# Segmented search for the nearest rows, even spread of first attention maxima, and four mask row buffers

**Trace summary.** How to read it: one execution, slowest core, us unless ns; L and a number is a source line. 1 busy time by engine, 2 the same in 40 slices (tenths; PEclk the granted TensorE clock), 3 DMA queues, 4 the chain that set the end, 5 groups by cost and what they waited for, 6 DMA issues and landing times.

```text
span 3100.7 us, 42461 instructions
## 1 busy us (share of the span) xinstructions
PE 2762.3 (89%) x15717; PEld 1352.3 (44%) x15717; DVE 1896.8 (61%) x3808; ACT 1025.2 (33%) x1207; POOL 883.1 (28%) x1234
## 2 busy tenths in 40 slices
PE   4567897999689687999999999999999999999998
PEld 4455443222134342444545444444454444444444
DVE  7898726899934558768686868686842324430022
ACT  3344301444300064454545454545466011110000
POOL 2000000000047500566656566656576000000000
PEclk7688998999889899999999999999999999999999
DMA  9899993000089520211111111111211897979797
GB/s 347 329 389 386 373 394 154 0 0 0 27 339 406 230 112 38 75 56 71 65 55 66 55 65 55 66 69 52 86 59 66 329 390 301 389 308 386 304 402 295
DMA packets 69222, 588.37 MB, mean 190 GB/s; under 512 B 7456, under 2 KB 15648, under 8 KB 38992
## 3 DMA queue, kind: packets, MB, share of 16 engines
q1 hardware_dynamic: 51200, 505.43, 41.5%
q10 hardware_dynamic: 12944, 71.31, 6.1%
q0 software_dynamic: 4928, 9.61, 1.0%
HBM read 509.78 MB, written 76.55 MB: 189 GB/s over the span
## 4 chain that ended last, share of the span: by engine, by line
PE 57%; DVE 15%; issue 12%; DMA 9%; POOL 5%; ACT 2%; DVEq 0%; POOLq 0%; ACTq 0%
PE PS L671 9%; PE PS L672 8%; PE PS L673 8%; DVE near L1520 7%; PE PS L960 6%; DMA adjT_tiles<-tiles 5%; PE PS L873 5%; PE PS L938 5%; PE PS L942 4%; POOL adj_rows L620 3%; PE PS L974 3%; DMA adj_rows<-in_adj_dram 2%; PE PS L664 2%; PE PS L855 2%; DVE tiles L1511 2%
## 5 line engine op out<-in xcount | busy, mean ns | idle before, releaser
L1520 DVE CUSTOM_DVE_ANT_0 near<-PS,tiles 128x512 bf16<-128x512 f32 x1024 | 670.1, 687 | 194.9 <-PE PS L873 191.9
L643 POOL TENSOR_TENSOR work<-work 128x256 f32<-128x256 f32 x512 | 364.7, 749 | 388.3 <-PE PS L960 364.2
L643 POOL TENSOR_TENSOR maskb<-maskb 128x256 f32<-128x256 f32 x504 | 366.5, 764 | 204.9 <-PE PS L960 191.3
L873 PE MATMUL PS<-R,qst 128*128 128x512 f16 x1024 | 355.7, 388 | 73.0 <-DVE rs_part L1520 67.3
L671 PE MATMUL PS<-tiles,XA 128*128 128x512 f16 x976 | 376.1, 385 | 36.7 <-issue 26.4
L938 PE MATMUL PS<-qst,R 128*128 128x256 f16 x2048 | 397.0, 276 | 2.8 <-ACT work L1168 1.6
L942 PE MATMUL PS<-identb,tiles 128*128 128x256 bf16 x2048 | 396.6, 276 | 0.0
L1168 ACT ACTIVATE work<-PS,zero 128x1024 f32<-128x1024 f32 x256 | 279.4, 1114 | 290.7 <-PE PS L942 289.9
L672 PE MATMUL PS<-tiles,XA 128*128 128x512 f16 x976 | 375.2, 384 | 0.0
L673 PE MATMUL PS<-tiles,XA 128*128 128x512 f16 x976 | 374.2, 383 | 0.0
L1168 ACT ACTIVATE maskb<-PS,zero 128x1024 f32<-128x1024 f32 x256 | 279.4, 1114 | 274.2 <-PE PS L942 272.9
(11 more groups left out here) (228 smaller groups left out, 3739.3 us busy)
## 6 DMA issues: line engine op xcount, KB each, us to landing
tiles<-adjT_tiles SPq DMA_DIRECT2D x168, 2048.0 KB, 9.9
tiles<-in_adj_dram SPq DMA_DIRECT2D x32, 2048.0 KB, 10.4
adjT_tiles<-tiles ACTq DMA_DIRECT2D x32, 2048.0 KB, 7.5
adj_rows<-in_adj_dram SPq DMA_DIRECT2D x30, 2048.0 KB, 7.7
maskb<-in_adj_dram SPq DMA_DIRECT2D x2, 2048.0 KB, 11.1
R<-adjT_tiles SPq DMA_DIRECT2D x2, 2048.0 KB, 10.7
query_chunks<-work SPq DMA_DIRECT2D x6, 512.0 KB, 2.6
qst<-query_chunks SPq DMA_DIRECT2D x6, 512.0 KB, 3.3
```

The lines of the kernel that those rows point to most:

```text
L643: pool.tensor_tensor(even[:, pr, part], even[:, pr, part], odd[:, pr, part], ALU.add).then_inc(paired, 1)
L873: pe.matmul(ring_slot("score", c, qb, h, t), qst[:, q % 2, h, qb * P:(qb + 1) * P], kst[:, h, t * CH:(t + 1) * CH], start=True, stop=True) ...
L1520: dve.tensor_tensor_reduce(out=junk[:, n % 2, :], in0=bank(n % 2), in1=mask_of(b)[:, t * CH:(t + 1) * CH], scale=1.0, scalar=-3.0e38, op0= ...
```

**Starting point.**

| what | value |
|---|---|
| median of 3 runs | 3098.47 us |
| profiled execution: time, span | 3102.47 us, 3100.7 us |
| TensorE busy | 2762.3 us (89%) |
| VectorE busy | 1896.8 us (61%) |
| GpSimd busy | 883.1 us (28%) |
| DMA | 588.37 MB, mean 190 GB/s |

**Computes.**

```python
def _lap_mul(A, x):
    d = 1.0 / jnp.sqrt(jnp.sum(A, axis=-1))
    return d[:, None] * (A @ (d[:, None] * x))
...
    # layer 0, k = 4
    z = _lap_mul(A, x) @ W1 + b1
    z = jax.nn.leaky_relu(z, negative_slope=0.1)
    sq = jnp.sum(z * z, axis=-1)
    d2 = sq[:, None] + sq[None, :] - 2.0 * (z @ z.T)
    d2 = jnp.maximum(d2, 0.0)
    S = jnp.sqrt(d2 + 1e-10)
    S = jnp.exp(-S / (2.0 * sigma))
    order = jnp.argsort(-S, axis=-1)
    ranks = jnp.argsort(order, axis=-1)
    S = jnp.where(ranks < k, S, 0.0)
    A2 = S + A
    out = _lap_mul(A2, x) @ W2 + b2
...
    # layer 1: attention of 4 heads of 32, masked where adj == 0
    attn = jnp.einsum('nhc,mhc->hnm', q, k) / np.float32(np.sqrt(C))
    neg = jnp.where(mask[None], -jnp.inf, attn)
    m = jnp.max(neg, axis=-1, keepdims=True)
```

**Patch.** The search first reduces a key row to 64 maxima of segments of 64 columns, takes the four best segments, fetches them again by indirect DMA from a copy of the key row stored in device memory (four rings), and runs MAX8 and FIND_INDEX8 over the 256 fetched columns, two blocks later. Weights, degrees, scaled rows and table are made by quarters of eight blocks inside the loop. The fourth matmul of a key group becomes four matmuls of three rows each in different row strips of TensorE, ahead of the others. The gather takes its indices straight from the list. Maxima are 16 units in every stage j from 1 on; masks 0 to 3 have a row buffer each, and mask 0 is made before the last epilogue of the second product. Gate and blend pieces of the attention stand at other units, and the first turn of the projection is moved into the end of the second product.

```diff
+KROWS = 4
+SEG = 64
+NSEG = N // SEG
+LAG = 2
...
-BLEND_AT = 18
+GATE_UNITS = {1 + 4 * part: part for part in range(BPC + 1)}
+BLEND_UNITS = {31 + 8 * part: part for part in range(BLEND_PARTS)}
...
 def first_units(j):
-    units = [(qb, h, j - 1) for qb in range(2) for h in range(HEADS)] if 1 <= j else []
-    if 4 <= j < KT:
-        units += [(qb, h, t) for t in range(2 * (j - 4), min(2 * (j - 4) + 2, KT - 1))
-                  for qb in range(2, BPC) for h in range(HEADS)]
-    if j == KT:
-        units += [(qb, h, KT - 1) for qb in range(2, BPC) for h in range(HEADS)]
-    return units
+    return [(qb, h, j - 1) for qb in range(BPC) for h in range(HEADS)] if j >= 1 else []
...
+        cand = work[:, 0:KROWS * K_NEAR * SEG].rearrange("p (s n c) -> p s n c", s=KROWS, n=K_NEAR)
+        segmax = work[:, 2 * CH:2 * CH + 2 * NSEG].rearrange("p (s g) -> p s g", s=2)
...
-        key_rows = [tiles[:, 2, :], tiles[:, 3, :]]
+        key_rows = [tiles[:, i, :] for i in range(KROWS)]
...
-        row_bufs = [adj_rows[:, :], maskb[:, :, :].rearrange("p s n -> p (s n)").bitcast(f32)]
+        row_bufs = [maskb[:, :, :].rearrange("p s n -> p (s n)").bitcast(f32), tiles[:, 2, :], adj_rows[:, :],
+                    tiles[:, 3, :]]
...
+            def store_key_row(b):
+                s = b % KROWS
+                sp.wait_ge(keys_copied, (b + 1) * NG)
+                if b >= KROWS:
+                    sp.wait_ge(cand_in[s], 16 * K_NEAR * (b // KROWS))
+                sp.dma_start(krow_d[s].rearrange("(p g) c -> p (g c)", g=NSEG), key_rows[s]).then_inc(krows_out[s], 16)
+            for b in range(NB):
+                store_key_row(b)
             for q in range(TQ):
-                slot_free(K_AGG2, 0, q)
-                if q >= 2:
-                    sp.wait_ge(near_found, NB)
+                sp.wait_ge(krows_out[q], 16 * (NB // KROWS))
+                sp.wait_ge(rows_listed, NB - KROWS + q + 1)
...
+            def fetch_segments(b):
+                s = b % KROWS
+                pool.wait_ge(rows_listed, b + 1)
+                pool.wait_ge(krows_out[s], 16 * (b // KROWS + 1))
+                if b >= KROWS:
+                    pool.wait_ge(near_found, b - KROWS + 1)
+                for n in range(K_NEAR):
+                    pool.indirect_dma_start(
+                        out=cand[:, s, n, :], out_offset=None, in_=krow_d[s][:, :],
+                        in_offset=bass.IndirectOffsetOnAxis(ap=seg_row[:, s, n:n + 1], axis=0),
+                    ).then_inc(cand_in[s], 16)
+            for b in range(NB):
+                fetch_segments(b)
+            pool.wait_ge(table_out, 16 * TQ)
+            def gather(b):
+                s = b % BPC
+                if b >= BPC:
+                    pool.wait_ge(u_ready, b - BPC + 1)
                 for n in range(K_NEAR):
                     pool.indirect_dma_start(
                         out=gat[:, s, n, :], out_offset=None, in_=gtab[:, :],
-                        in_offset=bass.IndirectOffsetOnAxis(ap=idx_st[:, s, n:n + 1], axis=0),
+                        in_offset=bass.IndirectOffsetOnAxis(
+                            ap=near_idx[:, b * K_NEAR + n:b * K_NEAR + n + 1], axis=0),
                     ).then_inc(rows_gathered[s], 16)
-            for s in range(BPC):
-                gather(s, s)
-            with pool.Fori(1, NCH) as i:
-                for s in range(BPC):
-                    b = i * BPC + s
-                    pool.wait_ge(u_ready, b - 3)
-                    pool.wait_ge(rows_gathered[s], i * (16 * K_NEAR))
-                    gather(b, s)
+            for b in range(NB):
+                gather(b)
...
             def keys(b, first):
                 z_hi, z_lo = (part[:, ds(b * P, P)] for part in zT)
-                for g in range(NG):
+                for half in range(2):
                     if not first:
-                        pe.wait_ge(keys_copied, b * NG + (g + 1 - NG))
-                    for h in range(GRP // CH):
-                        o = g * GRP + h * CH
+                        pe.wait_ge(keys_copied, b * NG + (2 * half + 2 - NG))
+                    for r in range(4):
+                        o, strip = (4 * half + r) * CH, slice(C * r, C * r + JD)
+                        pe.matmul(PS[:, o:o + CH], ones3[strip, :], sq3[strip, o:o + CH], start=True, stop=False,
+                                  skip_group_check=True, tile_position=(C * r, 0))
+                    for r in range(4):
+                        o = (4 * half + r) * CH
                         hi, lo = (part[:, o:o + CH] for part in zT)
-                        pe.matmul(PS[:, o:o + CH], z_hi, hi, start=True, stop=False)
-                        pe.matmul(PS[:, o:o + CH], z_hi, lo, start=False, stop=False)
-                        pe.matmul(PS[:, o:o + CH], z_lo, hi, start=False, stop=False)
-                        ins = pe.matmul(PS[:, o:o + CH], ones3[:, :], sq3[:, o:o + CH], start=False,
-                                        stop=True)
-                    ins.then_inc(keys_ready, 1)
+                        pe.matmul(PS[:, o:o + CH], z_hi, hi, start=False, stop=False, skip_group_check=True)
+                        pe.matmul(PS[:, o:o + CH], z_hi, lo, start=False, stop=False, skip_group_check=True)
+                        ins = pe.matmul(PS[:, o:o + CH], z_lo, hi, start=False, stop=True, skip_group_check=True)
+                        if r % 2 == 1:
+                            ins.then_inc(keys_ready, 1)
...
+            for b in range(NB):
+                keys(b)
+                for q in range(TQ - 1):
+                    if b == BPQ * q + 12:
+                        weights_near(q)
+                    if b == BPQ * q + 14:
+                        root_near(q)
+                    if b == BPQ * q + 17:
+                        store_table(q)
+            store_table(TQ - 2)
+            weights_near(TQ - 1)
+            root_near(TQ - 1)
+            store_table(TQ - 1)
...
                     chain.leave(NCH // 2 - 1)
+                    make_mask(0)
                     epilogue(NCH - 1, 1)
...
-            def keep_places(b, s):
-                dve.wait_ge(near_found, b + 1)
-                mark(dve.tensor_copy(near_idx[:, ds(b * K_NEAR, K_NEAR)], idx8[:, s, 0:K_NEAR]))
-            def search(b, s, first):
-                dve.wait_ge(keys_copied, b * NG + NG)
-                apart(dve)
-                mark(dve.max(top8[:, s, :], key_rows[s]))
-                if not first:
-                    keep_places(b - 1, 1 - s)
+            def list_segments(b):
+                s, r = b % 2, b % KROWS
+                dve.wait_ge(keys_copied, (b + 1) * NG)
+                link(dve.tensor_reduce(segmax[:, s, :], key_rows[r].rearrange("p (g c) -> p g c", c=SEG),
+                                       X_AX, ALU.max))
+                link(dve.max(top8[:, s, :], segmax[:, s, :]))
+                link(dve.max_index(idx8[:, s, :], top8[:, s, :], segmax[:, s, :]))
+                link(dve.tensor_scalar(seg_neg[:, s, 0:K_NEAR], idx8[:, s, 0:K_NEAR], -1.0, None, ALU.mult))
+                link(dve.max(seg_of[:, b, :], seg_neg[:, s, :]))
+                dve.tensor_scalar(seg_row[:, r, 0:K_NEAR], seg_of[:, b, 0:K_NEAR], -1.0, row_base[:, 0:1],
+                                  ALU.mult, ALU.add).then_inc(rows_listed, 1)
+            def search(b):
+                r = b % KROWS
+                dve.wait_ge(cand_in[r], 16 * K_NEAR * (b // KROWS + 1))
+                found = cand[:, r, :, :].rearrange("p n c -> p (n c)")
+                link(dve.max(key_of[:, b, :], found))
+                dve.max_index(pos_of[:, b, :], key_of[:, b, :], found).then_inc(near_found, 1)
...
+            def place_near(q):
+                part = slice(q * BPQ, (q + 1) * BPQ)
+                pl, pt, sp_, st = (t[:, part, :] for t in (place, place_t, spot, seg_step))
+                seg = seg_of[:, part, :]
+                ns = near_block(near_s[:, :])[:, part, :]
+                dve.wait_ge(near_found, (q + 1) * BPQ)
+                mark(dve.scalar_tensor_tensor(ns, key_of[:, part, 0:K_NEAR], -2.0 / SPLIT ** 2,
+                                              over_features(sqn[:, part], BPQ, K_NEAR), ALU.mult, ALU.add))
+                mark(dve.tensor_copy(sp_, pos_of[:, part, 0:K_NEAR]))
+                mark(dve.tensor_tensor(st, seg[:, :, 0:JD], seg[:, :, 1:K_NEAR], ALU.subtract))
                 settle()
-                apart(dve)
-                dve.max_index(idx8[:, s, :], top8[:, s, :], key_rows[s]).then_inc(near_found, 1)
-                mark(dve.tensor_copy(near_key[:, ds(b * K_NEAR, K_NEAR)], top8[:, s, 0:K_NEAR]))
-            search(0, 0, True)
-            search(1, 1, False)
-            with dve.Fori(1, NB // 2) as i:
-                chain.enter(i, 1, 6)
-                search(i * 2, 0, False)
-                search(i * 2 + 1, 1, False)
-            chain.leave(NB // 2 - 1)
-            keep_places(NB - 1, 1)
-            settle()
```

(189 more changed lines are left out.)

78 lines of the change are left out of this document (18 added, 60 removed).

**Outcome.** The kernel now needs 3.8% less time.

The changed kernel takes 2981.4 us (median of 4 runs, 2975.94 to 2984.87) against 3097.12 us before (median of 4 runs): a ratio of 0.9623, 95% interval 0.9605 to 0.9641, or 116 us less. "Search" is from the first VectorE operation on a key row to the end of the last index search. "Attention" is from the first exponential to the first matmul of the third product on tile R, 2404.5 us before and 2278.0 us after.

What follows compares the result with a forecast made beforehand. The prediction took VectorE to pace the search, tile loads to limit the second product and TensorE to bound the attention: 3098 - 55 - 20 - 12 - 2 = 3009, predicted as 3010 us, range 2980 to 3045.

Steps and rivals of the forecast that it cites:

- Search: Index search: one VectorE pass kept, 6.5 us a block plus 24 us preparation, about 232 us, 59 us less, counted as 55.
- Second product: Behind the search: gathers end some 25 us earlier, but later-starting tile loads then limit the stage; 20 us less.
- Projection: Projection stages: 16 units take 16 to 17 us in each of seven stages, about 14 us less, counted as 12.
- Moved turn: First projection turn, moved into the end of the second product: 2 us less.
- Attention: Attention stage: bound by TensorE, busy 94% there, so nothing gained.
- The way to a slower kernel: Search: 20 us round trip of store and fetch, search 340 us, kernel near 3115 us; chance of slower 0.04.

**Why the prediction held, and where its sum was short.**

The forecast was 3010 us, 2980 to 3045, and faster; the measured 2981.4 us lies just above the low end. Search and projection were right, the second product was mis-sized by half, and the attention, put at nothing, showed 11 us in the traces. That the time still fell inside the range is in part luck, 1.4 us from its end.

**The main cause is the search, and it took two engines.** The search fell from 291.4 to 237.1 us, because VectorE reads each 4096-column key row once instead of twice (6.44 us a block instead of 9.1) and TensorE makes the row faster as well. With the full search put back into the changed kernel it took 3074.4 us, with the one-by-one key-sum matmuls put back 3065.9 us, against 2981.4 us; in each some 30 us are a late store of the table (last section), and the searches were 61 and 50 us longer. With the weights and the table made once behind the search, the full search cost 67 us (3034.4 against 2967.0 us), as much as the search itself grew (283.5 against 215.7 us).

The two parts need each other. Against a search of 291.4 us with neither, faster key rows with the full search leave one of 283.5 us (298.5 us where the quarters are prepared inside the loop), the segmented search with the sums one by one takes 286.7 us, and both together take 237.1 us. The profile before shows why. These are lines of its chain of waits, 600 to 612 us (start, us, what):

```profile
600.34 0.32 PE PS L819
600.66 0.32 PE PS L816
600.98 0.22 PE PS L817
601.20 0.22 PE PS L818
601.41 0.32 PE PS L819
```

A matmul of three rows and the one behind it take 0.32 us each, the other two 0.22 us. A group takes 601.41 - 600.34 = 1.07 us, and a block of eight 8.56 us: TensorE stood half a microsecond behind VectorE's 9.1 us. In the changed kernel each 512 columns still have one matmul of three rows, but those of four such groups go together, each in its own row strip, ahead of the twelve products. TensorE's timeline of the kernel after (start, us, what, count):

```profile
660.39 0.40 PE L858 MATMUL PS<-maskb,ones 3*128 3x512 bf16 x4
660.72 0.39 PE L863 MATMUL PS<-R 128*128 128x512 f16 x1
...
663.41 0.40 PE L858 MATMUL PS<-maskb,ones 3*128 3x512 bf16 x4
```

Half a block takes 663.41 - 660.39 = 3.02 us, a block 6.04 us. The four start within 0.01 us of each other and take 0.40 us together, where one alone takes 0.38 us.

On this the Trainium skill's page "TensorE: Matmul & The Clock Gate", Part 3, The mechanism, says that matmuls at different row positions of the array overlap and together last hardly longer than one; the trace agrees, with 0.40 us for four against 0.38 us for one. In all, the strips add about 0.42 us to the half block's twelve products at 0.217 us.

**Search: predicted 59 us less, counted as 55; measured 54.3.** The estimate was 6.5 us a block and 24 us for the preparation inside the loop; it is 6.44 us and 21 us. What that sum of 232 us lacked is the end, where VectorE waits 8.4 us for the last fetches; the 4 us held back because the other engines fitted narrowly happened to cover most of it. TensorE was put at 5.7 to 7 us beside it, at 0.22 us a matmul. That held, at 6.04 us, because of the strips, a reason that the prediction did not give; by the same rate the kernel before would have had 6.9 us a block and slack, where it had 8.56 us.

**Second product: predicted 20 us less, measured 43, of which 4 belong to the moved turn below. This step failed.** The reasoning was that the gathers would end 25 us earlier, but that the tile loads, starting later for two of four slots, would then limit the stage. The loads of those two slots did start later, but not too late: with all four slots freed one by one, the first was issued at 754.8 us, 32 us ahead of the search's end. Two things then added up. The gathers started 14.3 us behind the search instead of 30.0 us. And four gathers took 5.1 us instead of 5.9 us, since the copy of their indices had gone (0.8 us, where about 1 us a block had been counted), which makes 25 us over all gathers, so that TensorE's wait before the last near rows fell from 14.67 to 2.12 us. The kernel before with the direct indices alone took 3074.7 us, 22 us less, and its time from the first gather to the first key projection fell from 211.0 to 191.3 us, which the tile loads would not have allowed had they set the end.

The reason given for the earlier start, work by quarters, was also wrong in part. Made once behind the search, the same preparation let the gathers start at 19.0 us, 4.7 us later than by quarters, and the search ended 21 us earlier, as VectorE, which paces the loop, no longer stopped for it. That kernel took 2967.0 us: the quarters cost 14 us of what the change could have brought. The rest of the difference to the kernel before lies in the table's store: 16.2 us there, 8.7 us here, and 9.4 us in the kernel before with the direct indices, whose store is the same. So about 7 us of the 15.7 us hang on when tile loads ran beside the store (last section), and about 8 us at most on the quarters.

**Projection: predicted 12 us less, measured 12.9.** A stage with 16 units takes 15.5 us against an estimated 16 to 17. No kernel had this part alone; the stage took 146.7 to 149.4 us in the five profiled kernels with the new units and 159.6 to 160.4 us in the three with the old ones. **Moved turn: 2 us predicted;** from the last weights' matmul of the second product to the first key projection it is 7.8 us instead of 11.9 us.

**Attention: nothing predicted, 11.5 us in the traces. This zero failed too.** TensorE was taken as the limit, busy 94%. With gate and blend pieces spread in the kernel before, and nothing else changed, the profiled attention fell by 8.9 us; over all profiles it took 1146.3 to 1151.3 us in the six kernels with the spread and 1155.9 and 1157.8 us in the two without. The time of the kernel with the spread alone did not move (ratio 1.0001, 0.9981 to 1.0020), so what the spread is worth in time, 6 us at most there, stays open, and so does the wait that it takes away.

**The way to a slower kernel** was a round trip of store and fetch longer than two blocks. It did not occur: VectorE waited 8.4 us in all for fetched segments, and a store of a key row landed in 6.9 us. Little room was left: from 560 to 740 us the DMA engines were 0.88 busy.

**What to carry to other kernels.**

Before a pass is taken off the engine that paces a stage, read the next engine's pace from the starts of its instructions, with the extra 0.1 us at each change between the two kinds of matmul: here the second engine stood at 8.56 us behind 9.1 us, and either part alone left the search within 8 us of its old length. Work that is split up to be done early must go to an engine with slack; put into the loop that the same engine paces, it cost its full 21 us and gave 5 back. A chain of indirect DMAs is priced by everything between two issues, so 0.8 us a block was worth some 20 us at the end of a 200 us stage. A store that the next stage waits for is priced with what other queues hold at that moment: the same 512 KB took 8.2 or 38.2 us.

**What the runs showed that was not expected.**

The store of the last table quarter, 512 KB, landed 8.2 us after its issue in the changed kernel, but 38.2 and 39.3 us after it in the two kernels whose search was slowed (the full search put back, the one-by-one key sums put back). The DMA queues show why. These are the packets, MB and share of the 16 engines from 858 to 888 us of the kernel with the full search put back; q1 has the tile loads and q10 the store:

```profile
q1 hardware_dynamic: 850, 12.35, 96.2%
q10 hardware_dynamic: 850, 0.44, 4.8%
```

The two queues took turns, a packet of 512 B of the store for one of up to 16 KB of the loads. By these shares a pair of packets takes one engine 0.57 us. The store has 1040 packets, 65 for each engine if they are spread evenly, so I estimate 37 us, and it took 38.2 us. In the changed kernel TensorE waited 8.44 us for the last quarter's scaled columns and freed no tile slot, so the loads ran out, and the store went through from 797 to 801 us:

```profile
q10 hardware_dynamic: 1024, 0.52, 42.8%
q1 hardware_dynamic: 60, 0.72, 42.2%
```

The prediction had no term for this; the pause of the loads at that moment is luck, and some 30 us hung on it. The kernel before had its share of it. Its whole table, 2 MB, took 16.16 us, as its chain of waits has it:

```profile
858.86 16.16 DMA scaled_x_rows<-R
```

Of the 4112 packets the last 275 took from 867 to 875 us, beside 209 packets of tile loads. With the loads at rest the same 2 MB landed in 8.7 us.

The Trainium skill's page "DMA: Bandwidth & Descriptors", Queues, rings and completion order, says that each DMA engine goes round its queues and changes only at a packet's end. The trace agrees, with 850 packets from each of the two queues in the same 30 us.
